# First gate-up step with a tile's tokens as TensorE's weights and its h turned, constant products among the opening's turns, low parts on VectorE

**Profiler page.** One profiled execution on the slowest core, in us unless ns is written; L12 is line 12 of the kernel. 1 busy time (PEld: TensorE's weight loads), 2 busy tenths in 40 slices (PEclk: granted clock), 3 DMA queues, 4 the chain that ended last, 5 costly groups with the idle time before them and its releaser, 6 DMA issues.

```text
span 82.5 us, 1292 instructions; the slowest of 8 cores (75.9 to 82.5 us)
## 1 busy us (share of the span) xinstructions
PE 76.8 (93%) x488; PEld 71.2 (86%) x488; DVE 55.9 (68%) x94; ACT 36.2 (44%) x63; POOL 11.4 (14%) x23
## 2 busy tenths in 40 slices
PE   4993799999999999999999999999999999999960
PEld 4982799999999898999999999999988888888950
DVE  0046949305718579878889879867988999558740
ACT  6003950007237468388666683929281180201200
POOL 3033851900000000000000000000000000360800
PEclk9999955555579999999999999999999999999997
DMA  1879959999999979896989831000000000000051
GB/s 33 243 151 330 329 142 347 358 344 317 259 239 328 326 259 315 173 309 165 306 212 295 235 78 43 0 0 0 0 0 0 0 0 0 0 8 0 0 191 64
DMA packets 5334, 13.20 MB, mean 160 GB/s; under 512 B 848, under 2 KB 1104, under 8 KB 5200
## 3 DMA queue, kind: packets, MB, share of 16 engines
q1 hardware_dynamic: 5328, 13.11, 53.9%
HBM read 12.59 MB, written 0.52 MB: 159 GB/s over the span
## 4 chain that ended last, share of the span: by engine, by line
PE 87%; DMA 4%; DVE 2%; ACT 1%; POOL 1%; issue 1%
PE gu_bank L445 37%; PE sum_bank L387 28%; PE gu_bank L483 7%; PE sum_bank L403 6%; PE gu_bank L403 5%; DMA X<-x 4%; PE turn_bank L394 3%; DVE bn L524 1%; ACT xT_hi L294 1%; POOL rstd L265 1%; DVE xhat L624 1%; ACT gu_w L301 1%; DVE out_sb L669 1%; PE gu_bank L394 0%; POOL var_eps L262 0%
## 5 line engine op out<-in xcount | busy, mean ns | idle before, releaser
L445 PE MATMUL gu_bank<-xT_hi,gu_w 128*128 128x256 f32 x160 | 24.1, 297 | 0.0
L445 PEld LDWEIGHTS gu_bank<-xT_hi,gu_w 128*128 128x128 f32 x160 | 22.6, 205 | 0.6
L387 PE MATMUL sum_bank<-down_w,hT 128*128 128x512 f32 x60 | 15.5, 393 | 0.0
L543 DVE TENSOR_TENSOR gu_w<-gu_raw,gu_w 128x1024 fp32r<-128x1024 f32 x10 | 12.2, 1224 | 3.0 <-ACT gu_w L312 3.0
L445 PE MATMUL gu_bank<-xT_lo,gu_w 128*128 128x256 f32 x80 | 13.5, 293 | 0.0
L387 PEld LDWEIGHTS sum_bank<-down_w,hT 128*128 128x128 f32 x60 | 10.8, 189 | 1.9
L330 ACT ACTIVATE silu_gate<-gu_bank 128x256 f32<-128x256 f32 x10 | 3.8, 384 | 18.5 <-PE gu_bank L445 11.8
L445 PEld LDWEIGHTS gu_bank<-xT_lo,gu_w 128*128 128x128 f32 x80 | 11.8, 205 | 0.0
L312 ACT ACTIVATE gu_w<-gu_raw 128x1024 fp32r<-128x1024 f32 x10 | 10.5, 1047 | 1.1 <-DMA gu_raw<-pairs 1.0
L387 PE MATMUL sum_bank<-fuse_w,rT 128*128 128x512 f32 x42 | 10.1, 392 | 0.0
L262 POOL TENSOR_TENSOR var_eps<-mean_var,eps 128x1 f32<-128x1 f32 x4 | 0.8, 192 | 62.6 <-DVE mean_var L526 62.6
(11 more groups left out here) (63 smaller groups left out, 90.4 us busy)
## 6 DMA issues: line engine op xcount, KB each, us to landing
gu_raw<-pairs SPq DMA_DIRECT2D x13, 512.0 KB, 10.1
third_raw<-thirds SPq DMA_DIRECT2D x11, 256.0 KB, 9.2
q_val<-q_w SPq DMA_DIRECT2D x1, 1024.0 KB, 8.2
X<-x SPq DMA_DIRECT2D x2, 256.0 KB, 3.4
gu_raw<-pairs SPq DMA_DIRECT2D x2, 256.0 KB, 5.8
q_zero<-q_zeros SPq DMA_DIRECT2D x1, 256.0 KB, 8.6
q_scale<-q_scales SPq DMA_DIRECT2D x1, 256.0 KB, 11.2
bias_sb<-bias SPq DMA_DIRECT2D x1, 256.0 KB, 11.1
```

What stands on the lines that cost most here:

```text
L387: mm = pe.matmul(ps, a, b, start=(first and j == 0), stop=(last and j == len(pairs) - 1))
L445: mm = pe.matmul(dst, gu_w[:, slot, part, col:col + P], xT[:, k, :], start=(t == 0 and k == 0), stop=(t == 2 and k == K - 1))
L543: dve.tensor_tensor(lo, gu_raw[:, i % GU_RAW_SLOTS, :], hi.bitcast(F32), ALU.subtract) \
```

**Timings so far.**

- time, median of 3 runs: 84.1 us (84.08 to 84.17)
- the profiled execution: 84.29 us, span of its slowest core 82.5 us
- spans of the 8 cores: 75.9 to 82.5 us
- PE busy: 76.8 us (93% of the span)
- DVE busy: 55.9 us (68%)
- ACT busy: 36.2 us (44%)
- POOL busy: 11.4 us (14%)
- DMA: 13.20 MB, mean 160 GB/s
- 46 constant products, line 492: 5.1 us busy

**Task.**

```python
n = layernorm(x)
delta = n @ gate_w.T - local_point          # branch, S = 128
up = n @ up_w.T
approx = up @ local_approx_output.T
for m in 1..6:
    approx += (keep_m * up * delta**m * exp(-discount[m-1])) @ fuse_weight[:, :, m-1].T
ffn = (silu(n @ ffn_gate_w.T) * (n @ ffn_up_w.T)) @ ffn_down_w.T     # F = 1248
x = x + approx + ffn
out = x + layernorm(x) @ ((qweight - zeros) * scales).T + bias
```

**Patch.** The first step now takes a tile of tokens as TensorE's weights and 256 columns of the network's weights (128 of gate and 128 of up, host order changed for it) as the moving operand, so a product gives tokens x (gate, up) in one bank for each tile; its h has the tokens on the partitions and is turned by two transposes before it is split. The first step's products are put in a new order, and the second step has an order of its own (high parts, then low parts of the tokens, then low parts of the weights). The low parts of the first weights move from GpSimd to VectorE, both tiles' statistics come ahead of both normalizations, and ScalarE splits first weights and turned tiles in turn. The 46 constant products of 128 columns become 7 of 512 columns at the start, 3 after each tile of x has landed, 2 before each turn and 3 behind the second turn. The local point and the discounts ride with the branch's weights in one transfer.

```diff
-WARM_PRODUCTS = 46
-
-
-def block_kernel(nc, x, pairs, thirds, local_point, discount, q_w, q_scales, q_zeros, bias, out):
+WARM_COLUMNS = 512
+
+
+WARM_START, WARM_STATS, WARM_NORM, WARM_ROUND = 7, 3, 2, 3
...
+        first_bank = [gu_bank[0], sum_bank[1]]
+
         def up_bank(s):
 
-            return (sum_bank[1], 0) if s == 0 else (gu_bank[s % GU_BANKS], T)
+            return (turn_bank[1], 0) if s == 1 else (gu_bank[s % GU_BANKS], T)
...
-            for half in range(2):
-                pool.wait_ge(gu_hi, half + 1)
-                cols = slice(half * H, (half + 1) * H)
-                pool.tensor_tensor(gu_w[:, 0, 1, cols], gu_raw[:, 0, cols], gu_w[:, 0, 0, cols].bitcast(F32),
-                                   ALU.subtract).then_inc(first_gu_lo, 1)
-
-
-            pool.wait_ge(discount_loaded, 16)
-            pool.tensor_scalar(minus_disc[:, :], disc[:, :], -1.0, None, ALU.mult).then_inc(minus_disc_ready, 1)
+            pool.wait_ge(gu_loaded[BRANCH_STEP], 16)
+            pool.tensor_copy(lp[:, :], gu_raw[:, BRANCH_STEP, POINT:DISCOUNT]).then_inc(point_copied, 1)
+            pool.tensor_scalar(minus_disc[:, :], gu_raw[:, BRANCH_STEP, DISCOUNT:RAW_W], -1.0, None, ALU.mult) \
...
+            def first_silu():
+                act.wait_ge(first_tile_done, 1)
+                act.activation(silu_gate[:, 0, token_tile(0)], first_bank[0][:, 0:P], ACT.Silu) \
+                    .then_inc(first_silu_done, 1)
+                act.wait_ge(gu_done, 1)
+                act.activation(silu_gate[:, 0, token_tile(1)], first_bank[1][:, 0:P], ACT.Silu) \
+                    .then_inc(silu_done, 1)
...
             def split_h(f):
-                act.wait_ge(h_ready, f + 1)
+                if f == 0:
+                    act.wait_ge(first_h_turned, 1)
+                    src = turn_bank[0][:, 0:T]
+                else:
+                    act.wait_ge(h_ready, f + 1)
+                    src = h[:, f % 2, :]
                 if f >= H_SLOTS:
                     act.wait_ge(down_done, f - H_SLOTS + 1)
-                act.activation(hT[:, f % H_SLOTS, 0, :], h[:, f % 2, :], ACT.Copy).then_inc(h_hi, 1)
+                act.activation(hT[:, f % H_SLOTS, 0, :], src, ACT.Copy).then_inc(h_hi, 1)
...
+            first_gu_hi(0)
             split_turned(0, 0)
-            for half in range(2):
-                first_gu_hi(half)
+            first_gu_hi(1)
+            split_turned(0, 1)
...
-            def first_term(i, half, part, xT, first, last):
-
-                ps = (gu_bank[0], up_bank(0)[0])[half]
+            def warm_up(n):
+
+                for _ in range(n):
+                    pe.matmul(gu_bank[1][:, 0:WARM_COLUMNS], warm[:, 0:P], warm[:, :], start=True, stop=True)
+
+            def half_term(s, half, part, xT, first, last):
+
+                bank, at = up_bank(s) if half else (gu_bank[s % GU_BANKS], 0)
                 for k in range(K):
                     col = half * H + k * P
-                    mm = pe.matmul(ps[:, token_tile(i)], gu_w[:, 0, part, col:col + P], xT[:, k, token_tile(i)],
+                    mm = pe.matmul(bank[:, at:at + T], gu_w[:, s % GU_SLOTS, part, col:col + P], xT[:, k, :],
                                    start=(first and k == 0), stop=(last and k == K - 1))
                 return mm
 
+            def first_turns():
+                for i in range(TILES):
+                    pe.wait_ge(x_loaded[i], 16)
+                    warm_up(WARM_STATS)
+                    pe.wait_ge(mean_ready, i + 1)
+                pe.wait_ge(rstd_ready, 1)
+                warm_up(WARM_NORM)
+                turn(0, 0)
+                pe.wait_ge(rstd_ready, 2)
+                warm_up(WARM_NORM)
+                turn(0, 1)
+                warm_up(WARM_ROUND)
+
+            def first_term(i, ks, part, xT, first=False, last=False):
+
+                for k in ks:
+                    mm = pe.matmul(first_bank[i][:, 0:2 * P], xT[:, k, token_tile(i)],
+                                   gu_w[:, 0, part, 2 * k * P:2 * (k + 1) * P],
+                                   start=(first and k == ks[0]), stop=(last and k == ks[-1]))
+                return mm
+
             def first_gate_up():
+                near, far = range(K // 2), range(K // 2, K)
                 pe.wait_ge(xT_hi_ready[0][0], 1)
                 pe.wait_ge(gu_hi, 1)
-                first_term(0, 0, 0, xT_hi, True, False)
+                first_term(0, near, 0, xT_hi, first=True)
+                pe.wait_ge(first_gu_lo, 1)
+                first_term(0, near, 1, xT_hi)
+                pe.wait_ge(gu_hi, 2)
+                first_term(0, far, 0, xT_hi)
                 pe.wait_ge(xT_lo_ready[0], 1)
-                first_term(0, 0, 0, xT_lo, False, False)
-                pe.wait_ge(gu_hi, 2)
-                first_term(0, 1, 0, xT_hi, True, False)
-                turn(0, 1)
-                first_term(0, 1, 0, xT_lo, False, False)
-                pe.wait_ge(first_gu_lo, 1)
-                first_term(0, 0, 1, xT_hi, False, True)
+                first_term(0, near, 0, xT_lo)
+                first_term(0, far, 0, xT_lo)
+                pe.wait_ge(xT_hi_ready[0][1], 1)
+                first_term(1, near, 0, xT_hi, first=True)
+                first_term(1, near, 1, xT_hi)
+                first_term(1, far, 0, xT_hi)
                 pe.wait_ge(first_gu_lo, 2)
-                first_term(0, 1, 1, xT_hi, False, True)
-                pe.wait_ge(xT_hi_ready[0][1], 1)
+                first_term(1, far, 1, xT_hi)
+                first_term(0, far, 1, xT_hi, last=True).then_inc(first_tile_done, 1)
+                pe.wait_ge(xT_lo_ready[0], 2)
+                first_term(1, near, 0, xT_lo)
+                first_term(1, far, 0, xT_lo, last=True).then_inc(gu_done, 1)
+
+            def turn_first_h():
+                pe.wait_ge(first_h_ready, 1)
+                pe.wait_ge(h_ready, 1)
+                for i in range(TILES):
+                    mm = pe.transpose(turn_bank[0][:, token_tile(i)], h[:, 0, token_tile(i)], ident[:, :])
+                mm.then_inc(first_h_turned, 1)
+
+            def second_gate_up():
+
+                pe.wait_ge(gu_hi, gu_hi_count(1))
                 for half in range(2):
-                    first_term(1, half, 0, xT_hi, True, False)
-                    first_term(1, half, 1, xT_hi, False, False)
-                pe.wait_ge(xT_lo_ready[0], 2)
+                    half_term(1, half, 0, xT_hi, True, False)
                 for half in range(2):
-                    mm = first_term(1, half, 0, xT_lo, False, True)
+                    half_term(1, half, 0, xT_lo, False, False)
+                pe.wait_ge(gu_lo, 1)
+                for half in range(2):
+                    mm = half_term(1, half, 1, xT_hi, False, True)
                 mm.then_inc(gu_done, 1)
...
-            for _ in range(WARM_PRODUCTS):
-                pe.matmul(gu_bank[0][:, 0:P], warm[:, :], warm[:, :], start=True, stop=True)
+            warm_up(WARM_START)
             pe.wait_ge(ident_ready, 1)
-            turn(0, 0)
+            first_turns()
             first_gate_up()
-            for s in range(STEPS + DOWN_LAG):
-                if 0 < s < STEPS:
+            second_gate_up()
+            turn_first_h()
+            for s in range(2, STEPS + DOWN_LAG):
+                if s < STEPS:
                     gate_up(s)
-                f = chunk_of(s - DOWN_LAG) if s >= DOWN_LAG else None
+                f = chunk_of(s - DOWN_LAG)
...
+            def first_gu_split(half):
+                dve.wait_ge(gu_hi, half + 1)
+                cols = slice(half * H, (half + 1) * H)
+                dve.tensor_tensor(gu_w[:, 0, 1, cols], gu_raw[:, 0, cols], gu_w[:, 0, 0, cols].bitcast(F32),
+                                  ALU.subtract).then_inc(first_gu_lo, 1)
...
+            def first_gated():
+                for i, silus, ready in ((0, first_silu_done, first_h_ready), (1, silu_done, h_ready)):
+                    dve.wait_ge(silus, 1)
+                    dve.tensor_tensor(h[:, 0, token_tile(i)], first_bank[i][:, P:2 * P],
+                                      silu_gate[:, 0, token_tile(i)], ALU.mult).then_inc(ready, 1)
...
-                if i == 0:
-                    first_norm(0)
-            split_turned(0, 0)
-            first_norm(1)
-            i, k, ks, bank = FIRST[1]
-            dve.wait_ge(turned[0], 2)
-            dve.tensor_copy(xT_hi[:, k:k + ks, token_tile(i)],
-                            bank[:, 0:ks * P].rearrange("p (k n) -> p k n", k=ks)) \
-                .then_inc(xT_hi_ready[0][1], 1)
-            split_turned(0, 1)
+            for i in range(TILES):
+                first_norm(i)
+            for i in range(TILES):
+                first_gu_split(i)
+                split_turned(0, i)
             split_gu(1)
             for s in range(STEPS + 1):
                 before = s - 1
                 if before == BRANCH_STEP:
...
-        "pairs": np.concatenate([gate_up, fuse]),
```

(78 more changed lines are left out.)

**Estimate beforehand.** TensorE's clock was taken to set the time where the change acts. Span 75.9 - 3.1 (earlier step two) + 0.2 (turns) = 73.0 us, plus 1.8 for the run and 0.4 for the slowest core: 75.2 us, range 74.2 to 78.2.

**Outcome.** The kernel now needs 9.7% less time.

The kernel takes 75.96 us after the change (median of 4 runs, 75.81 to 76.27) against 84.13 us before (84.08 to 85.45): a ratio of 0.9035, 95% interval 0.8998 to 0.9071. The predicted 75.2 us was 0.8 us low; the range of 74.2 to 78.2 us holds the time. The profiled execution took 75.92 us. In all that follows a time is the median over every execution of a kernel, and a ratio is taken over the fast executions alone, without those over 1.5% above the kernel's fastest or with one half of the cores (0 to 3, 4 to 7) behind the other at a lower clock.

What follows compares the result with a forecast made beforehand.

Steps and rivals of the forecast that it cites:

- constant products in the waits: TensorE's opening: constant products thin its waits; the main case has the clock kept on all cores, span 73.0 us.
- products of 128 columns (narrow) cost as much as those of 256 (wide): Step one on TensorE: 24 products of 256 columns replace 48 of 128, at 0.11 us each, removing about 2.6 us.
- Step two at 11.3 us: TensorE: step one starts near 8.4 us, its 24 products end near 11.3 us, 3.1 us before core 2's 14.39.
- The turn of h: TensorE, after step one's products: the two turns of h give back about 0.2 us.
- what the run adds: Whole kernel: the run adds 1.8 us to its span of 73.0 us, making 74.8 us.
- allowance of 0.4 us for the slowest of eight cores: Whole kernel: 0.4 us added to 74.8 us for the slowest of eight cores, making 75.2 us.
- Low parts off GpSimd: Opening: low parts of first weights leave GpSimd (2.69 us), beside which VectorE's second normalization took 1.52 us; no separate gain.
- strongest way: Start: fewer products idle TensorE before x lands, clock falls some 6 us earlier, costs 3 us more: 84.9 us; slower 0.03.
- milder case: Clock still falls on some core; full loss gives 81.4 us, but denser 256-column products restore it sooner: 77 to 78 us.

**Why the prediction was right.**

**The main cause is TensorE's clock.** Before, six to eight of the eight cores lost the full clock in each execution; in the profiled one seven fell from 2.4 to 1.2 GHz between 9 and 11 us and stayed there until 20 to 24 us, with mean clocks of 0.912 to 0.937, and the one core that never fell had a span of 75.9 us where the slowest had 82.5. After the change all cores stay at 0.996 or more. Filling TensorE's two waits in the old kernel with nine constant products (four of 128 columns at the start were left out, and nothing else changed) brought the time from 84.2 to 78.6 us: 5.6 of the 8.2 us. The prediction took it that constant products in the waits would keep the clock on all cores, and it was kept; it argued this without a row that shows it.

**The rest is the number of products in the first step.** The prediction said that products of 128 columns (narrow) cost as much as those of 256 (wide), so that 24 in place of 48 remove 2.6 us. Cutting the new kernel's products in two, with the clock kept, lengthened TensorE's first step from 3.0 to 5.5 us and the time from 75.96 to 78.97 us. The step was right: 2.5 us in the queue, where 2.6 were forecast (0.11 us for a narrow product, 0.12 to 0.13 us for a wide one), and 3.0 us in the time. What else the change holds brought nothing: with 48 narrow products and the clock kept, the new kernel took 78.97 us and the old one 78.6 us. So the two causes come to 5.6 + 3.0 = 8.6 us, 0.4 us more than was measured; what takes that back was not isolated, and the new wait below is one candidate.

**Step two at 11.3 us.** The trace after has it at 11.2 to 12.3 us over the eight cores (14.39 us on the core of before that kept its clock). On two cores it is late because their first step starts at 9.2 and 9.3 us instead of 8.2 to 8.6. There the constant products themselves were in the way. On core 3 the first normalized tile is there at 6.24 us (5.69 + 0.55), but TensorE is still at its constant products, whose weight loads start 0.43 us apart, half speed (see the last section), until the turn at 7.50 us:

```profile
5.69 0.55 DVE L708 TENSOR_SCALAR xhat<-X,mean_var,rstd 128x512 f32<-128x512 f32 x1
...
6.54 0.15 PEld L426 LDWEIGHTS gu_bank<-warm 128*128 128x128 bf16 x1 [0.28 <-issue]
6.97 0.15 PEld L426 LDWEIGHTS gu_bank<-warm 128*128 128x128 bf16 x1 [0.28 <-issue]
7.50 0.60 PE L419 MATMUL turn_bank<-ident,xhat 128*128 128x128 f32 x4
```

On core 6 it is the same, 6.05 and 7.41 us; on core 1, whose loads came closer together from 5 us on, the turn followed at 6.41 us on a tile of 6.04 us. The prediction gave the constant products no price.

**The turn of h was under-priced.** The prediction gave two turns 0.2 us, which they take (15.28 to 15.45 us on core 4), and no wait. On the slowest core TensorE stood idle 0.78 us ahead of them, because the h of the first step stands on VectorE behind the split of the third step's weights, whose transfer landed at 12.39 us. The prediction's sum was 75.9 us, the span of the old core that kept its clock, less 3.1 us for the earlier second step, plus 0.2 us for the turns: 73.0 us of span, then 1.8 us for what the run adds and 0.4 us for the slowest core. On the fastest cores the wait is absent, and their spans, 72.9 to 73.2 us, are those of the sum. The four slowest, 73.8 to 74.1 us, are two with this wait and two with the late opening. The allowance of 0.4 us for the slowest of eight cores was the term of the sum that was too small: it came to 1.1 us (74.1 - 73.0). That the wait is the cause on its two cores, and the constant products on the other two, is read from the traces; no run moved the split of the weights. With 46 short constant products at the start and none in the waits, the first step began at 7.8 to 8.2 us on all eight cores, which fits the second reading.

**Low parts off GpSimd.** The prediction named them beside the gain, without a price. They had no part in it that a run shows: with the low parts put back on GpSimd the kernel took 76.07 us. VectorE's second normalization, 1.52 us beside GpSimd before, took 0.55 us in that run too, where both normalizations come ahead of the low parts (it starts at 6.54 us, GpSimd at 8.02 us).

**The ways to the other side.** The prediction's strongest way was that fewer products at the start let the clock fall before x lands, at 84.9 us (its own terms, 75.2 + 6.6 + 3, give 84.8). It did not come: the seven products of 512 columns lasted from 1.44 us past the arrival of x near 4.1 us, because at 0.43 us each they ran at half speed (below); at 0.215 us each they would have ended near 2.9 us. The milder case, in which wide products bring a fallen clock back sooner, at 77 to 78 us, did show: with the waits left open and wide products the mean clock of a core that fell was 0.974 to 0.977, with narrow ones 0.917 to 0.937. As an estimate from these means and spans of 75 and 82 us, that is some 4 us at half speed against 10 to 14 us. The times were 77.32 and 84.08 us. No trace was kept of a core that fell under wide products; in all nine traced cores that fell, the clock rose only after the wide products of the second step had begun (they began between 18.0 and 18.9 us, it rose between 20.2 and 23.9 us).

**What the prediction could not say** is which part keeps the clock. Neither is needed alone: wide products with open waits (no constant product in them) took 77.32 us, narrow ones with filled waits 78.97 us, and only narrow products with open waits fell back to 84.08 us. What decides which core falls stays open: with narrow products and open waits, the two cores that idled longest, 1.48 and 1.82 us in the opening, fell, and the six that idled 0.9 to 1.3 us did not, but in the old kernel a core with waits of 1.19 and 1.30 us kept its clock.

**What to carry to other kernels.**

Look at the clock of each core before counting products: a program that ends with its slowest core pays for one that falls as for eight. Where TensorE has to wait early in a kernel, fill the wait with constant products, and make the first real products as wide as the later ones, since here a product of 128 columns took 0.11 us and one of 256 only 0.12 to 0.13 us; each of the two kept most of the clock, and both together all of it. Do not put more constant products there than the wait holds: they come ahead of the real work in TensorE's queue, and here they held up the first turn on two of eight cores by over 1 us. An operand that TensorE must turn itself brings a wait into its queue: look at what stands ahead of its producer on the other engines.

**What the hardware showed that was not expected.**

The first constant products ran at half speed while the record called the clock full. On core 4 of the kernel after, weight loads in the timeline:

```profile
1.84 0.15 PEld L426 LDWEIGHTS gu_bank<-warm 128*128 128x128 bf16 x1 [0.28 <-issue]
...
2.27 0.15 PEld L426 LDWEIGHTS gu_bank<-warm 128*128 128x128 bf16 x1 [0.28 <-issue]
...
2.70 0.15 PEld L426 LDWEIGHTS gu_bank<-warm 128*128 128x128 bf16 x1 [0.28 <-issue]
```

And the same core by stretches, and the durations (shortest, median, longest, in ns) of all its constant products:

```profile
0.00:4.00 4.00, 2.56 (x7) 0.89 (x7) 0.48 (x1) 1.49 (x2) 0.79 (x9) 1.00 0.49 137
...
L426 PE MATMUL gu_bank<-warm x20: 376/380/635, 1.4 to 8.5; 128*128 128x512 bf16 x20
```

The weight loads of successive products of 512 columns start 0.43 us apart, and the clock of that stretch is given as 1.00. Three of the same products between 8.06 and 8.87 us, with a latency of 0.38 us for one, were 0.215 us apart ((0.81 - 0.38) / 2), half of that. So a 1.00 ahead of the first change that a trace records need not be the full clock; the spacing of equal products tells it. The Trainium skill, "TensorE: Matmul & The Clock Gate", Part 1, says that "the default state is throttled, and activity releases the throttle", and gives 426.7 ns between products of 512 columns at the lower clock; this trace agrees with both.
